# Key differences accumulated in PSUM, and expert weights split in two for the f32r product

### Which function is being tuned?

```
# attention, 16 heads of 64, layer-normed X
P = X @ W_in + b_in;  Q, K, V, G = split(P)
d2 = |q|^2 + |k|^2 - 2 q.k
W = (1e-4 + sqrt(max(d2, 0))) ** -2
W = W / (1e-4 + sum(W, over keys))
H = G * (W @ V);  x = x + H @ W_out + b_out

# experts, E = 8, top 2, D = 256, DE = 704
y = rmsnorm(layernorm(x))
h = silu(y @ W1[e].T) * (y @ W2[e].T)
x = x + sum over the 2 experts of  w[e] * (h @ W3[e].T)
```

### Which lines change?

Block 0 of the distances is made from the keys as they are, and each later block b adds the product of the queries with the difference of key block b and b-1 to what PSUM holds, so that it ends at the distances of block b. The query's norm is then added once, in block 0, as an f32 product of the squares with a constant (`norm_q`, `norm_rows`, `q_n` and `k_n` go). VectorE makes the differences from the copied keys (`step_k`), after the copy of V, and splits them in high and low; the copy of G moves to the end. In the experts, `w1` and `w2` of a tile and its rows are split in a high part (ScalarE for the weights, VectorE for the rows) and a low part (VectorE), and up and gate are three f32r products; the turn of the hidden rows now stands before both halves. The parts lie in tensors that attention no longer needs.

```diff
-QK_STEPS = (0, 0, 4, 8, 12, 15, 18, 21, 24)
+QK_STEPS = (0, 0, 4, 8, 12, 15, 18, 22, 24)
...
-    terms = ((k_hi[:, s_blk], q_hi), (k_hi[:, s_blk], q_lo), (k_lo[:, s_blk], q_hi), (k_n[:], q_n))
+    terms = ((k_hi[:, s_blk], q_hi), (k_hi[:, s_blk], q_lo), (k_lo[:, s_blk], q_hi))
+    if b == 0:
+        terms += ((cst[:, C_SQ:C_SQ + P], q_sq(n)),)
...
-    mm = pe.matmul(ps_s[:, h, t], k[r], q[r, t], start=i == 0, stop=i == len(terms) - 1)
+    mm = pe.matmul(ps_s[:, h, t], k[r], q[r, t], start=b == i == 0, stop=i == len(terms) - 1,
+                   skip_group_check=b > 0)
...
+def step_k(n):
+    dve.wait_ge(S_.k_cp, n + 1)
+    dve.tensor_copy(k_step[:, 0:P], k32[:, 0:P])
+    dve.tensor_tensor(k_step[:, P:], k32[:, P:], k32[:, 0:T - P], ALU.subtract).then_inc(S_.step_ok, 1)
...
     # VectorE, end of a pair
     copy_values(p)
+    if ahead >= 1:
+        copy_vt(p + 1)
     if ahead == 2:
+        step_k(p + 2)
         split_high(p + 2)
     if ahead >= 1:
-        copy_vt(p + 1, p + 3 if ahead == 2 else PAIRS)
-    if ahead == 2:
-        norm_rows(p + 2)
-    if ahead >= 1:
-        copy_g(p + 1)
         copy_v(p + 1)
     if ahead == 2:
         split_low(p + 2)
         copy_k2(p + 2)
+    if ahead >= 1:
+        copy_g(p + 1)
...
     # TensorE, up_gate
-    mm = pe.matmul(ps_s[:, k, j * HALF:j * HALF + DEH], y_tt[:, par, c],
-                   w12[:, bass.ds(slot, 1), k, c, j * DEH:(j + 1) * DEH], start=c == 0, stop=c == DC - 1)
+    if j == 0:
+        pe.wait_ge(S_.wlo_ok, 2 * DC * i + k * DC + c + 1)
+    w_hi, w_lo = columns(W_HI[par][k * DC + c], j), columns(W_LO[par][k * DC + c], j)
+    for n, (y, w) in enumerate(((y_hi, w_hi), (y_hi, w_lo), (y_lo, w_hi))):
+        mm = pe.matmul(ps_s[:, k, j * HALF:j * HALF + DEH], y[:, par, c], w,
+                       start=n == c == 0, stop=n == 2 and c == DC - 1)
...
     # TensorE, expert_tile
-    up_gate(i, par, 0, slot, n == 0)
     if n >= 1:
         turn_h(i - 1, 1 - par, n == 1)
-    up_gate(i, par, 1, slot, n == 0)
+    up_gate(i, par, 0, n == 0)
+    up_gate(i, par, 1, n == 0)
...
     # VectorE, expert_tile (ScalarE alike, with high_parts, silu and copy_out)
-    gated(i, par, 0, n)
     if n >= 1:
         copy_h(i - 1, 1 - par, n - 1)
+    if not last:
+        low_parts(i + 1, 1 - par, slot, 0, DC)
+    gated(i, par, 0, n)
+    if not last:
+        low_parts(i + 1, 1 - par, slot, DC, 2 * DC)
     gated(i, par, 1, n)
```

More of the change, by code:

```diff
@@ L58 @@
 NEG = -1e9
-C_ID, C_SQ, C_ONES, C_SK, C_ROWS, C_LO, C_HM, C_IOTA, C_UNIT, C_VM, C_W = 0, 128, 256, 320, 322, 323, 324, 332, 340, 341, 341 + XSLOT[-1]
+C_ID, C_SQ, C_ONES, C_SK, C_HM, C_IOTA, C_UNIT, C_VM, C_W = 0, 128, 256, 320, 322, 330, 338, 339, 339 + XSLOT[-1]
 R_TRI, R_ONES, R_POS, R_TILE, R_STEP, R_EXCL, R_SIGN, R_TOK = 0, P, 2 * P, 3 * P, 3 * P + ET, 3 * P + ET + NT, 3 * P + ET + NT + 9 * E, 3 * P + ET + NT + 10 * E
@@ L75, in constants @@
         r = slice(h * DH, (h + 1) * DH)
-        c[r, C_SQ + h * DH:C_SQ + h * DH + 2] = 0.25
         c[r, C_SK + h] = 1.0
-        c[h * DH:h * DH + 2, C_ROWS] = 1.0
-        c[h * DH + 1, C_LO] = -1.0
+    c[:, C_SQ:C_SQ + P] = 0.25
     c[:, C_ONES:C_ONES + DH] = 1.0
@@ L146, in program @@
         k_lo = sb("k_lo", [P, T], F32R)
-        q_n = sb("q_n", [P, T], F32R)
-        k_n = sb("k_n", [P, P], F32R)
+        k_step = sb("k_step", [P, T])
         k2 = sb("k2", [P, NB])
@@ L155, in program, with q_sq @@
         rinv = sb("rinv", [P, T])
-        q32, k32, q_sq, v_t = qk, norms, qk_sq, qk_sq
+        q32, k32, v_t = qk, norms, qk_sq
+        def q_sq(n):
+            return o_raw if isinstance(n, int) and n == 0 else qk_sq
         acc_w = v_aug[:].rearrange("p a b t -> p a (b t)")
@@ L221, in program, with whole, pieces, columns @@
         y_in = qk[:, 0:2 * D].rearrange("p (s d) -> p s d", s=2)
-        y_tt = qk[:, 2 * D:4 * D].rearrange("p (s c t) -> p s c t", s=2, c=DC)
+        y_hi, y_lo = (w[:].rearrange("p c k n -> p (c k n)").rearrange("p (s c t) -> p s c t", s=2, c=DC) for w in (wqk_hi, wqk_lo))
+        wvg_flat = [w[:].rearrange("p c h n -> p (c h n)") for w in (wvg_hi, wvg_lo)]
+        x_hi_flat, x_lo_flat = (v[:].rearrange("p c t -> p (c t)") for v in (xn_hi, xn_lo))
+        def whole(v, at=0):
+            return ((0, DE, v[:, at:at + DE]),)
+        W_HI = ([whole(x_hi_flat, kc * DE) for kc in range(2 * DC)],
+                [whole(q_hi), whole(k_hi), ((0, DEH, wvg_flat[0][:, 0:DEH]), (DEH, DE, wvg_flat[1][:, 0:DEH])), whole(x_hi_flat, 2 * DC * DE)])
+        W_LO = ([whole(x_lo_flat, kc * DE) for kc in range(2 * DC)],
+                [whole(q_lo), whole(k_lo), whole(x_lo_flat, 2 * DC * DE),
+                 ((0, DEH, x_hi_flat[:, 5 * DE:5 * DE + DEH]), (DEH, DE, x_lo_flat[:, 5 * DE:5 * DE + DEH]))])
+        def pieces(his, los):
+            cuts = sorted({a for a, _, _ in his + los} | {DE})
+            for a, b in zip(cuts, cuts[1:]):
+                hi, lo = (next(v[:, a - a0:b - a0] for a0, b0, v in parts if a0 <= a and b <= b0) for parts in (his, los))
+                yield a, b, hi, lo
+        def columns(parts, j):
+            return next(v[:, j * DEH - a:(j + 1) * DEH - a] for a, b, v in parts if a <= j * DEH and (j + 1) * DEH <= b)
         s_up = rinv[:, 0:DE]
@@ L266, in program @@
         names = ("x_in", "xb_in", "cst_in", "c_in", "fill_s", "fill_ok", "xnb_ok", "max8_ok", "at_ok", "stats_ok", "aggr_ok", "std_ok", "rstd_ok", "xn_ok", "tr_ok", "xnt_ok",
-                 "qk_in", "vg_in", "wqk_ok", "wvg_ok", "xh_ok", "x2_in", "q_proj", "k_proj", "v_proj", "g_proj", "norm_mm", "k2_mm",
-                 "v_turned", "s_ready", "av_blk", "sum_mm", "q_ok", "k_cp", "vt_ok", "g_ok", "hi_ok", "split_ok", "qn1", "qn_ok", "k2_ok",
+                 "qk_in", "vg_in", "wqk_ok", "wvg_ok", "xh_ok", "x2_in", "q_proj", "k_proj", "v_proj", "g_proj", "k2_mm",
+                 "v_turned", "s_ready", "av_blk", "sum_mm", "q_ok", "k_cp", "vt_ok", "g_ok", "hi_ok", "split_ok", "step_ok", "k2_ok",
                  "v_ok", "max_ok", "h_ok", "sqq_ok", "sqk_ok", "add0_ok", "add_ok", "addb_ok", "gr_ok", "sqrt_ok", "ln_ok", "w_ok", "rln_ok", "r_ok", "h_out",
-                 "eps_ok", "oraw_ok", "wo_in", "kn_ok", "bp_ok",
-                 "kv_mm", "k_ok", "kv_ok", "xb_ok",
+                 "eps_ok", "oraw_ok", "wo_in", "bp_ok",
+                 "kv_mm", "k_ok", "kv_ok", "whi_ok", "xb_ok",
                  "ht_in", "ht_odd", "y_mm", "pt_mm", "xt_mm", "avx_mm", "q_mm", "ot_mm", "lg_mm", "out_mm", "yt_mm", "gl_mm",
@@ L275, in program @@
                  "pta_ok", "lr1", "r1_ok", "lr2", "r2_ok", "ms_ok", "lr3", "r3_ok", "exp_ok",
-                 "x1b_ok", "sub_ok", "base_ok", "top_ok", "ctx_in", "topf_ok", "dlt_ok", "pe_ok", "pw_ok", "wf_ok",
+                 "x1b_ok", "sub_ok", "base_ok", "top_ok", "ctx_in", "topf_ok", "dlt_ok", "pe_ok", "pw_ok", "wlo_ok",
                  "rc_in", "oh_ok", "a_ok", "rank_mm", "rt_ok", "tab_ok", "slot_ok", "hl_ok", "oh2_ok", "tok_mm", "tok_ok",
@@ L499, in project_first @@
                     mm.then_inc((S_.q_proj, S_.k_proj)[k], 1)
[L501 to L508, removed]
             def norm_k(n, out):
@@ L512, in norm_k @@
                 if not (isinstance(n, int) and n == 0):
-                    pe.wait_ge(S_.qn_ok, n + 1)
+                    pe.wait_ge(S_.max_ok, NB * n - 1)
                 for b in range(SB):
@@ L550, in distances @@
                     pe.wait_ge(S_.split_ok, n + 1)
-                    pe.wait_ge(S_.qn_ok, n + 1)
-                    pe.wait_ge(S_.kn_ok, 1)
+                    pe.wait_ge(S_.sqq_ok, n + 1)
                     pe.wait_ge(S_.k2_ok, n + 1)
@@ L612, in pair @@
                     project_v(p + 1, p + 3 if ahead == 2 else PAIRS)
-                    if ahead == 2:
-                        norm_q(p + 2)
                     project_g(p + 1, ps_s[:, 1])
@@ L624, in _ @@
             project_first()
-            norm_q(0)
             project_v(0, None)
@@ L640, in _ @@
             project_g(0, ps_p, 2)
-            norm_q(1)
             norm_k(1, ps_s[:, 0])
@@ L827, in turn_in @@
                 if not (isinstance(i, int) and i == 0):
-                    pe.wait_ge(S_.ytt_ok, i)
+                    pe.wait_ge(S_.ytt_ok, 2 * i)
                 for c in range(DC):
@@ L831, in turn_in, with up_gate @@
                 mm.then_inc(S_.yt2_mm, 1)
-            def up_gate(i, par, j, slot, lead):
+            def up_gate(i, par, j, lead):
                 if not lead:
@@ L870, in expert_tile @@
             def expert_tile(i, par, k, n, last=False):
-                slot = slot_of(i)
                 count = pe.value_load(tab_i[0:1, bass.ds(i, 1)], min_val=64, max_val=64 * E)
-                pe.wait_ge(S_.e_in, count)
-                pe.wait_ge(S_.ytt_ok, i + 1)
-                up_gate(i, par, 0, slot, n == 0)
                 if n >= 1:
                     turn_h(i - 1, 1 - par, n == 1)
-                up_gate(i, par, 1, slot, n == 0)
```

(93 more changed lines are left out.)

### Where does the old version spend its time?

The page is one execution under the profiler, slowest core; times in us unless marked ns, Lnnn a source line. Parts: engine busy times, 40 slices in busy tenths (PEclk is TensorE's granted clock), DMA queues, the critical chain, the costliest instruction groups (busy, mean ns, idle before and its releaser), DMA issues.

```text
span 1483.8 us, 22919 instructions
## 1 busy us (share of the span) xinstructions
PE 1370.3 (92%) x7209; PEld 869.1 (59%) x7210; DVE 992.5 (67%) x1479; ACT 935.4 (63%) x710; POOL 606.5 (41%) x516
## 2 busy tenths in 40 slices
PE   5899999999999999999998947999974999999995
PEld 4545555555555555555554615888862666666663
DVE  7978888898888888888988564888866221221220
ACT  1789999999999999999999921333330222222221
POOL 5344454446355544644454062333321333333331
PEclk9999999999999999999999878999986999999998
DMA  5000000000000000000000033222300243313312
GB/s 150 15 1 15 29 21 21 14 28 14 17 26 28 14 14 28 21 21 14 21 14 19 9 121 116 65 64 64 122 29 15 61 113 87 90 32 87 88 34 71
DMA packets 68829, 67.25 MB, mean 45 GB/s; under 512 B 6752, under 2 KB 61280, under 8 KB 68768
## 3 DMA queue, kind: packets, MB, share of 16 engines
q1 hardware_dynamic: 61504, 56.91, 12.0%
q0 software_dynamic: 7296, 9.97, 3.9%
HBM read 49.03 MB, written 19.92 MB: 46 GB/s over the span
## 4 chain that ended last, share of the span: by engine, by line
PE 78%; DVE 9%; issue 6%; ACT 3%; DMA 2%; POOL 1%; DVEq 0%; POOLq 0%; SPq 0%; ACTq 0%
PE ps_s L568 15%; PE ps_s L838 13%; PE ps_o L583 12%; PE ps_p L471 9%; PE ps_o L863 7%; PE ps_o L660 4%; PE ps_s L471 2%; PE ps_s L693 2%; PE ps_s L721 2%; DVE wts L1042 2%; PE ps_s L515 2%; PE ps_p L596 2%; PE ps_p L851 2%; ACT wts L1549 2%; PE ps_s L507 2%
## 5 line engine op out<-in xcount | busy, mean ns | idle before, releaser
L1704 POOL TENSOR_TENSOR v_aug<-v_aug,wts 128x1024 f32<-128x1024 f32 x96 | 233.0, 2427 | 347.7 <-DVE v_aug L1031 347.3
L1042 DVE TENSOR_SCALAR wts<-ps_s,k 128x1024 f32<-128x1024 f32 x240 | 297.0, 1279 | 91.0 <-PE ps_s L568 83.2
L1543 ACT ACTIVATE wts<-wts 128x4096 f32<-128x4096 f32 (+1 forms) x80 | 230.3, 2932 | 52.4 <-DVE wts L1042 32.7
L583 PE MATMUL ps_o<-wts,head_rows 128*64 128x512 f32 x1024 | 250.2, 612 | 3.6 <-ACT wts L1551 3.6
L1549 ACT ACTIVATE wts<-wts,eps_d 128x2048 f32<-128x2048 f32 (+1 forms) x96 | 246.1, 2564 | 0.2
L1551 ACT ACTIVATE wts<-wts 128x2048 f32<-128x2048 f32 (+1 forms) x96 | 238.4, 2484 | 3.1
L1463 DVE TENSOR_TENSOR wts<-rinv,ps_s 128x352 f32<-128x352 f32 x76 | 39.6, 521 | 253.5 <-ACT rinv L1621 170.4
L838 PE MATMUL ps_s<-wts,head_rows 128*128 x608 | 197.7, 469 | 3.1 <-issue 2.2
L838 PEld LDWEIGHTS ps_s<-wts,head_rows 128*128 128x128 f32 x608 | 110.3, 191 | 64.7 <-issue 16.8
L1621 ACT ACTIVATE rinv<-ps_s 128x352 f32<-128x352 f32 x76 | 35.3, 464 | 175.8 <-PE ps_s L838 175.8
L583 PEld LDWEIGHTS ps_o<-wts,head_rows 128*64 128x64 f32 x1024 | 63.3, 137 | 120.7 <-issue 114.9
(11 more groups left out here) (241 smaller groups left out, 2348.8 us busy)
## 6 DMA issues: line engine op xcount, KB each, us to landing
wts<-in_w SPq DMA_DIRECT2D x16, 704.0 KB, 5.5
raw<-in_w_in SPq DMA_DIRECT2D x64, 128.0 KB, 2.2
h_t<-o_raw SPq DMA_DIRECT2D x16, 512.0 KB, 2.7
head_rows<-h_t SPq DMA_DIRECT2D x16, 512.0 KB, 4.3
wts<-in_w SPq DMA_DIRECT2D x8, 640.0 KB, 7.1
acc<-wts SPq DMA_DIRECT2D x17, 128.0 KB, 1.8
wts<-in_x SPq DMA_DIRECT2D x2, 1024.0 KB, 5.7
wts<-in_x SPq DMA_DIRECT2D x1, 2048.0 KB, 9.2
```

Source lines behind the costliest of these rows:

```text
L583: mm = pe.matmul(ps_o[r, t], v_pair[:, b, r], wts[:, h, b, t], start=b == 0, stop=b == SB - 1)
L1042: dve.tensor_scalar(wts[:, h, b, :], ps_s[:, h, :], k2[:, 2 * b + h:2 * b + h + 1], 0.0, ALU.add, ALU.max).then_inc(S_.max_ok, 1)
L1543: act.activation(chunk(start, end), chunk(start, end), ACT.Sqrt).then_inc(S_.sqrt_ok, 1)
L1704: pool.tensor_tensor(acc_w[:, 0], acc_w[:, 0], wts[:, 0, b], ALU.add).then_inc(S_.add_ok, 1)
```

### What were the times without the change?

| | |
|---|---|
| time, median of 3 | 1489.39 us |
| profiled execution's own time / its span | 1485.64 / 1483.8 us |
| granted TensorE clock, mean | 0.968 |
| busy over the span | TensorE 1370.3, VectorE 992.5, ScalarE 935.4, GpSimd 606.5 us |
| busy from 60 to 900 us (attention) | TensorE 795.13, VectorE 693.82, ScalarE 766.25 us |
| busy from 1200 to 1484 us (experts) | TensorE 268.58, VectorE 54.96, ScalarE 60.91 us |
| chain that ended last | TensorE 78%, VectorE 9% |
| VectorE: subtraction of 128x1024 f32 (L985), mean in 500 to 604 us | 1219 ns |
| VectorE: norm rows, copy (L989) and second pass (L991), one of each | 1.21 and 1.28 us |
| ScalarE: one pass over 128x1024 (L1535), mean in 500 to 604 us | 1038 ns |

### What was expected?

TensorE and ScalarE were taken to share attention's limit, with ScalarE the limit after the change, and TensorE to limit the experts. Sum: 1489 - 25 (pairs) - 4 (start) - 27 (expert tiles) + 4 (first split) = 1437 us, range 1422 to 1459.

### Did it help?

Run time went down by 3.6%.

The changed kernel takes 1433.51 us, the median of 4 runs (1432.98 to 1438.0), against 1488.64 us for the kernel before (1487.73 to 1489.97). The ratio is 0.9636, with a 95% interval of 0.9614 to 0.9657: 55 us less.

What follows compares the result with a forecast made beforehand.

Steps and rivals of the forecast that it cites:

- only ScalarE's idle time can be won: Attention loop: TensorE saves about 3.7 us per pair, but ScalarE can give back only its 1.80 us of waiting.
- ScalarE's floor at 49.7 us: Attention loop: once its waiting is gone, ScalarE is the limit at some 49.7 us a pair.
- The forecast's 25 us: Attention loop: the gain over 14 pairs, from ScalarE's 1.80 us of idle time per pair.
- 4 us from the start: Attention's start: 4 us more gain, where the norm step lay before the first distances.
- 14 pairs at one price: Attention loop: ScalarE's 1.80 us per pair counted over 14 pairs, 25 us.
- the price of a product: Experts, up and gate: 0.165 us per split product of 352 columns, 4.0 us for 24, against 4.83 in f32.
- ScalarE and VectorE fit under the tile: Experts: with the splitting, ScalarE needs 5.0 and VectorE 5.8 us a tile, both under 7.9 us.
- The strongest way to the other side: Experts: copies and subtractions ahead of silu and gating close a 9.5 us loop; 35 us lost, 1496 us; slower 0.05.
- 4 us for the first tile's split: Experts' start: the first tile's split is exposed and adds 4 us.

### Why was the prediction right, and where it missed?

The forecast was 1437 us, in a range of 1422 to 1459; the kernel takes 1433.5 us, down from 1488.6. It put 29 us of gain down to attention and 23 us to the experts. So the total and the main mechanism came as forecast; two terms of its sum did not, and that the total is within 4 us is in part luck, as told at the end. With the attention half of the change alone the kernel took 1460.4 us, 29.3 us less than before, and with the expert half on top another 26.9 us less.

**The main cause.** TensorE's stay became shorter at two places where it set the pace. In attention one of four products of each distance block went, 0.23 us per half block: with a fourth product put back in seven of eight blocks the kernel took 1469.0 us, 35.5 us more than the changed kernel, and the time of a pair of heads, one round of attention's loop, went from 48.98 to 51.36 us (50.74 in the kernel before). That is some 6 us more than attention had gained; TensorE then waits 0.9 us a pair for the copy of G, which the change put last on VectorE. In the experts 16 f32 instructions of 4.83 us per tile became 24 f32r products of 3.95 us: with the f32 products back and all the splitting kept, it took 1459.1 us, 25.6 us more than the changed kernel.

**Attention: only ScalarE's idle time can be won. Right.** The forecast said that TensorE saves about 3.7 us per pair but that ScalarE, idle 1.80 us per pair, is the limit after that. The pair fell from 50.74 to 48.98 us, by 1.76 us, and ScalarE's wait at the root from 21.6 to 0.2 us in 600 us. With one more product left out of seven of the eight blocks, 3.2 us of TensorE per pair, the kernel took 1428.9 us, 4.6 less, and the pair 48.8 us. The level was misread, though: the forecast put ScalarE's floor at 49.7 us, and it is 49.0. The mean lengths of ScalarE's instructions in a pair of the kernel before add up to 49.7 us, but its passes are recorded with an overlap of about 0.1 us (one from 577.63 us for 1.91 us, the next from 579.45 us); idle time taken off the measured pair (50.74 - 1.80 = 48.94) gives the floor directly. The forecast's 25 us rest on the 1.80 us and not on this floor, so the misreading did no harm.

**Attention: 4 us from the start. Wrong.** The forecast took the work on the query's norm in the first pair for time that goes away. Read at ScalarE's first load of the logarithm's table, the start is 2.2 us longer instead (62.76 us before, 64.96 after). Three things failed in that step.

First, the norm product on TensorE was not on the path: before, it lay from 24.23 to 25.65 us, while the keys were still being split. Second, VectorE's two passes over the norm rows were on the path, from 28.58 to 31.1 us, but their 2.5 us went to the new pass of VectorE that makes the differences of the keys, 2.78 us where it takes 1.08 in the loop. So the first distances began at 31.63 us, where they had begun at 31.34. Third, the norm product now stands in the first distance block, which grew by 3.1 us:

```profile
31.34 0.50 PE L568 MATMUL ps_s<-q_hi,k_hi 64*128 64x512 f32 x2 [0.64 <-DVE k L996]
33.39 1.09 PE L544 MATMUL ps_o<-cst,qk_sq 128*128 128x128 f32 x8
```

```profile
31.63 0.80 PE L582 MATMUL ps_s<-q_hi,k_hi 64*128 64x512 f32 x2 [3.19 <-DVE k L1008]
36.81 1.09 PE L557 MATMUL ps_o<-cst,qk_sq 128*128 128x128 f32 x8
```

It took 2.05 us before and 5.18 us after. In the loop, at the full granted clock, the same block takes 3.32 us (612.41 to 615.73), so by an estimate from these rows some 1.3 us are the product and 1.9 us the clock: TensorE stood idle from 28.45 to 31.63 us, and the granted clock was the half, 1.2 GHz, from 28.8 to 35.6 us, where the kernel before was granted 1.00 from 22 to 42 us. The shorter blocks behind it gave 1.2 us back by the mark.

The difference pass was long because of GpSimd's square of the same keys beside it. With the square made to wait for it, the pass took 1.08 us and the distances began 0.70 us earlier. The Trainium skill, SBUF — State Buffer, section SBUF: two separate sides, says that a VectorE op with two SBUF inputs and a GpSimd op that reads SBUF exclude one another on a shared port pair, and that the one that starts later blocks for the whole length of the other. The trace agrees: the pass is recorded from 24.61 us, 0.10 us behind the square, and its 2.78 us are nearly the 1.83 us that the square had left and its own 1.08.

**What the forecast did not see: the first pair and the end.** The forecast counted 14 pairs at one price. The first pair in the loop gave more, 5.9 us: 56.81 us before (94.05 to 150.86) and 50.91 after (96.26 to 147.17), and ScalarE waited 7.6 us at the root there before and 2.0 us after. So here too nearly all the gain is ScalarE's idle time. The 13 pairs after it gave 23.0 us together (660 - 637 us, by loads at 150.86 and 810.54 before, 147.17 and 783.89 after).

The end gave 3.4 us back (72.33 us before and 75.74 after, from that last load to the row logarithm). The products of the context rows stand there:

```profile
833.62 11.78 PE L462 MATMUL ps_s<-w_x_sb,norms 128*128 128x32 f32 x80
```

```profile
806.29 15.90 PE L484 MATMUL ps_s<-w_x_sb,norms 128*128 128x32 f32 x80
```

Before, the granted clock fell to the half, 1.2 GHz, at 839 us, 5 us behind their start, and stayed there until 849 us; after, it fell at 807 us, 0.7 us behind their start, and stayed until 827 us. Over these products its mean was 0.72 and 0.53. With the attention half alone it was 0.60, and they took 14.03 us. VectorE waits for their end, and from there to the row logarithm it is 37.4 us in both kernels, so the 4.1 us lie on the path (they began 0.7 us sooner by the mark, which leaves 3.4). Why the clock fell sooner in the changed kernel no run shows. All together, 2.2 - 5.9 - 23.0 + 3.4 is, but for rounding, the -23.2 us between the two profiled executions.

**Experts: the price of a product. Right.** The spacing of 512 columns scaled to 352 gave 0.165 us per product and 4.0 us for 24; measured are 0.16 and 3.95. The tile fell from 8.59 to 7.92 us. The Trainium skill, FP8 and Floating Point Precision, section TensorE Precision Notes, says that true f32 takes four passes through the array. The trace agrees: with f32 back, 8 products took 4.73 us, 0.59 each, 3.7 times the 0.16 of an f32r product, so three of these are shorter than one f32.

**Experts: ScalarE and VectorE fit under the tile. Right in the sum, not in every tile.** In two tiles (1251.40 to 1267.24 us) they are busy 9.1 and 10.9 us, 4.5 and 5.5 us per tile, and with the f32 products back beside all their new work the experts took 349.0 us, as before the change (349.3). The strongest way to the other side, that copies and subtractions close a loop of 9.5 us, did not come: they work on the next tile's weights while TensorE is at this one. (The time given for that case, 1496 us, is 1 us off: 1489 - 29 + 35 is 1495.) But VectorE is late in every second tile, which takes 8.16 us and not 7.68:

```profile
1265.71 0.52 DVE L1488 TENSOR_TENSOR wts<-rinv,ps_s 128x352 f32<-128x352 f32 x1
1266.32 0.84 PE L866 MATMUL ps_p<-cst,wts 128*128 128x128 f32 x6 [0.17 <-issue]
1266.59 0.42 DVE L1470 TENSOR_TENSOR wqk_lo<-ps_o,wqk_hi 128x256 fp32r<-128x256 f32 x1
1267.24 0.42 PE L853 MATMUL ps_s<-q_hi,wqk_hi 128*128 128x352 f32 x1
```

TensorE's turn of the hidden rows begins 0.09 us behind VectorE's gating, and its first product 0.23 us behind the low part of the rows; two and four tiles later the distances are the same. In the tile between, both of VectorE's results were there 0.7 to 0.9 us ahead (at 1257.59 and 1258.37 us, for 1258.45 and 1259.08). The trace names no releaser but issue, and no run tests it, but the rows point to VectorE. In the stretch from 1259.08 us it begins its subtractions 2.84 us behind TensorE's first product and makes them in six passes of 3.9 us together, as those parts lie in more pieces; in the stretch from 1251.40 us it begins 2.02 us behind and makes four passes of 3.4 us. At 0.48 us in every second of 38 tiles this is, by an estimate, 9 us that the change does not collect.

**Experts: 4 us for the first tile's split. Wrong, in size.** ScalarE's first copies, tile 0's four among them, ran from 1096.5 to 1100.7 us, before the rows existed, and VectorE's four subtractions from 1108.54 to 1111.85 us, while the gather of the first rows was under way, for which TensorE waited 5.2 us in both kernels. From the first turn to the first product it took 1.57 us before and 1.71 after: 0.1 us, not 4. The step that failed took this split for work that TensorE waits for; it lay behind the gather.

**The luck in the total.** The two misses at the starts, 6 us too much gain forecast in attention and 4 us too little in the experts, nearly cancelled, and so did two effects outside the sum, 4.1 us more from the first pair than from a later one and 3.4 us less at the end.

### What carries over to other kernels?

When two engines are near the limit of a loop, take the second one's idle time per round off the measured round: here that was all the gain, though the first one saved more. 1.76 us came of the 3.7 us that TensorE was spared, and a further cut of 3.2 us brought 0.2. Look at the start by itself: work that the loop hides, or that sat in a gap of the start, can land on its path when it is moved. Three f32r products of split operands beat one f32 product here, where TensorE was the limit and the engines that split had room.

### What did the runs show of the hardware?

A VectorE subtraction of 128x896 from SBUF took 2.78 us beside a GpSimd multiplication from SBUF and 1.08 us without it, which I had not priced. An f32 product of the norm with 64 rows, at the end of both halves of block 0, cost nearly four times an f32r term: the block takes 3.32 us with it (612.41 to 615.73 us) and 1.59 without, 0.87 us for a half against 0.23 for a term.

The same 80 instructions on TensorE, the f32 products of the context rows, took 11.78, 14.03 and 15.90 us in three kernels, at a mean granted clock of 0.72, 0.60 and 0.53.
